# Multiplying the identity by itself in four waits of TensorE, in and before the last network

## The diff under test

A new function issues a number of fp32 products of the 128 by 128 identity with itself into a bank, each overwriting the one before. It is called in four places of TensorE's stream: 12 products after the last output of the attention is turned, 15 after the output projection, 10 ahead of the first product over the mixed tokens, and 10 ahead of the second half's paths. The product that follows in the stream, or nothing, uses the bank; no engine reads what these products leave there.

```diff
+def keep_clock(pe, bank, ident, n):
+    for _ in range(n):
+        pe.matmul(bank[:, 0:P], ident[:, :], ident[:, :], start=True, stop=True)
+
...
             turn_output(UNITS - 1)
+            keep_clock(pe, ps[ACC], ident, 12)
...
                     mm = pe.matmul(ps[4 + h][:, (t % HT) * D:(t % HT + 1) * D], onT[:, t * P:(t + 1) * P],
                                    woT[:, :], start=True, stop=True)
                 mm.then_inc(attn_ready, 1)
+            keep_clock(pe, ps[6], ident, 15)
...
+            keep_clock(pe, ps[6], ident, 10)
             hidden(0)
             scores(0)
...
             turn_paths(0)
+            keep_clock(pe, ps[HID_BANK[0][2]], ident, 10)
             paths(1)
             turn_paths(1)
```

## The computation

```python
x_mixed = _mix(x, mix_kernel)                       # three taps along the tokens
h = jnp.einsum('bsd,pdm->bspm', x_mixed, W1) + b1
stacked_paths = jnp.einsum('bspm,pmd->bspd', h, W2) + b2
scores = jnp.tanh(x_mixed @ Wo1 + bo1) @ Wo2 + bo2
weights = jax.nn.one_hot(jnp.argmax(scores, axis=-1), P, dtype=stacked_paths.dtype)
collapsed = jnp.einsum('bspd,bsp->bsd', stacked_paths, weights)
return _layernorm(x + collapsed, gamma, beta)
```

## Where the time went without the edit

| what | before |
|---|---|
| median time of 3 runs (lowest to highest) | 1507.59 us (1506.46 to 1508.42) |
| the profiled execution's own time, and its span | 1507.72 us, 1506.0 us |
| TensorE busy, share of the span | 94% |
| mean granted TensorE clock | 0.978 |
| last attention's output turned until the last network's first product | 1455.3 to 1459.0 us, clock 0.59 |
| first product over the normed tokens | 1473.3 to 1474.0 us, clock 0.50 |
| the same product for the second half of the tokens | 1478.6 to 1481.5 us, clock 1.00 |
| the paths' second product, second half of the tokens | 1491.8 to 1493.0 us, clock 0.50 |
| last turning of paths | 1498.0 to 1498.7 us, clock 1.00 |

### One profiled run, no edit

The page is one execution under the profiler, slowest core; times in us unless marked ns, Lnnn a source line. Parts: engine busy times, 40 slices in busy tenths (PEclk is TensorE's granted clock), DMA queues, the critical chain, the costliest instruction groups (busy, mean ns, idle before and its releaser), DMA issues. The chain is left out here.

```text
span 1506.0 us, 33442 instructions
## 1 busy us (share of the span) xinstructions
PE 1418.0 (94%) x13683; PEld 589.7 (39%) x13723; DVE 1218.9 (81%) x1655; ACT 1064.1 (71%) x1876; POOL 111.3 (7%) x228
## 2 busy tenths in 40 slices
PE   7999999599889799999999999999999999999976
PEld 3677878444455322222222322322222222222222
DVE  5666556644678899999999999999999999999025
ACT  1411211122255399999999999999999999999962
POOL 0000000300267200000000000000000000000010
PEclk9999999799999899999999999999999999999987
DMA  7822310011110000000000000000000000000000
GB/s 243 284 102 88 119 56 1 22 32 36 45 36 22 14 5 2 2 2 2 2 2 2 2 2 2 2 2 2 2 2 2 2 1 2 2 2 2 2 1 14
DMA packets 31831, 43.53 MB, mean 29 GB/s; under 512 B 4677, under 2 KB 27914, under 8 KB 30794
## 3 DMA queue, kind: packets, MB, share of 16 engines
q1 hardware_dynamic: 31690, 41.53, 8.2%
HBM read 41.00 MB, written 0.52 MB: 28 GB/s over the span
## 5 line engine op out<-in xcount | busy, mean ns | idle before, releaser
L1565 ACT ACTIVATE x_probs<-banks 128x512 f32<-128x512 f32 (+1 forms) x1632 | 876.9, 632 | 30.1 <-PE banks L1466 25.0
L1607 DVE TENSOR_REDUCE x_cmax<-banks 128x2 f32<-128x986 f32 x780 | 859.6, 1176 | 11.8 <-PE banks L1481 10.3
L1499 PE MATMUL banks<-x_probs,v_nat 128*9 128x256 f32 x6464 | 511.6, 384 | 3.0 <-ACT x_probs L1565 0.9
L1466 PE MATMUL banks<-x_qb,kT 64*128 64x512 bf16 (+1 forms) x1632 | 324.2, 379 | 3.7 <-ACT x_probs L1565 3.7
L1481 PE MATMUL banks<-kT,x_qa 64*128 64x493 bf16 x1560 | 300.5, 382 | 6.0 <-DVE x_cmax L1607 5.3
L1481 PEld LDWEIGHTS banks<-kT,x_qa 64*128 64x128 bf16 x1560 | 75.1, 93 | 338.7 <-DVE x_cmax L1607 262.6
L1466 PEld LDWEIGHTS banks<-x_qb,kT 64*128 64x128 bf16 (+1 forms) x1632 | 144.1, 94 | 100.4 <-ACT x_probs L1565 45.3
L1499 PEld LDWEIGHTS banks<-x_probs,v_nat 128*9 128x9 f32 x6464 | 96.9, 88 | 206.3 <-issue 178.5
L496 ACT ACTIVATE a_pr<-a_ms,a_nmax 128x6404 f32<-128x6404 f32 x8 | 45.1, 5644 | 148.4 <-DVE a_nmax L393 148.4
L420 DVE COPY a_pT<-banks 128x512 f32<-128x512 f32 (+1 forms) x104 | 69.0, 670 | 57.7 <-PE banks L305 57.7
L326 PE MATMUL banks<-a_pT,a_ctx 128*128 128x128 f32 (+1 forms) x816 | 109.7, 278 | 4.7 <-DVE a_pT L420 4.7
(11 more groups left out here) (245 smaller groups left out, 910.2 us busy)
## 6 DMA issues: line engine op xcount, KB each, us to landing
a_ms<-in_fside_1xSxS_dram SPq DMA_DIRECT2D x6, 3202.0 KB, 10.4
a_ms<-in_fside_1xSxS_dram SPq DMA_DIRECT2D x10, 512.0 KB, 4.4
a_chunk<-in_ctx_dram SPq DMA_DIRECT2D x12, 256.0 KB, 3.9
p_chunk<-in_ctx_dram SPq DMA_DIRECT2D x12, 256.0 KB, 2.9
a_ms<-in_fside_1xSxS_dram SPq DMA_DIRECT2D x1, 1154.0 KB, 8.0
m_w<-in_L_ffn_w_gate_dram SPq DMA_DIRECT2D x16, 64.0 KB, 1.8
m_w<-in_L_ffn_w_up_dram SPq DMA_DIRECT2D x16, 64.0 KB, 1.9
m_w<-in_L_ffn_w_down_dram SPq DMA_DIRECT2D x16, 64.0 KB, 1.9
```

Of the source, the lines that this page charges most:

```text
L1466: pe.matmul(bank[0:rows, :], kT[half, pair_of(u), kt * P:kt * P + rows], qb[half, u % 2, :], start=True, stop=True).then_inc(ring_ready, 1)
L1499: mm = pe.matmul(ps[ACC][at:at + HD + 1, first:first + n], vn[0:rows, kt, 2 * pair_of(u) + h, :], probs[0:rows, (u * KT + kt) % PB, h, fir ...
L1565: nc.scalar.activation(probs[0:rows, tile % PB, h, :], bank_of(item)[0:rows, :], ACT.Exp).then_inc(ring_done, 1)
L1607: nc.vector.tensor_reduce(cmax[:, u % 2, job // PIECES, job % PIECES, :], big[:, M_BANK + 2 * (n % 2):M_BANK + 2 * (n % 2) + 2, 0:PN], AX_ ...
```

## Timing with the edit

About level: a run takes 0.36% less time than it did.

| what | before | after |
|---|---|---|
| median time (lowest to highest), 7 runs each | 1508.08 us (1506.46 to 1508.57) | 1502.38 us (1501.24 to 1504.12) |
| ratio of the two, 95% interval | | 0.9964 (0.9953 to 0.9976) |
| the profiled execution's own time, and its span | 1507.72 us, 1506.0 us | 1501.24 us, 1499.5 us |
| mean granted TensorE clock | 0.978 | 0.986 |
| TensorE busy | 1418.0 us | 1429.2 us |

The kernel is 5.7 us faster by the medians. TensorE works 11.2 us more and the kernel ends earlier: here the busy time of an engine does not say what the kernel costs. The granted clock is that of TensorE, as a share of full speed. For a stretch it is a mean: the 0.59 of before from 1455.3 to 1459.0 us is 1.00 up to 1455.5 us and 0.50 from 1456.0 us on.

The account below looks back on a forecast made before the run. The last 50 us were taken as one chain between TensorE, ScalarE and VectorE, often at half TensorE clock. Four gains summed to 6.2 us, or 1501.4 us; 1501.8 us was predicted, range 1500.0 to 1504.4 us, 8 times in 10.

Parts of the forecast that it names:

- the four waits of TensorE hold the added products: TensorE's idle 3.75, 4.00, 2.86 and 2.90 us before four late stages just fit products of 3.2, 4.0, 2.7 and 2.7 us.
- the 15 would overrun their wait of 4.00 us: Second wait, after the output projection: 15 products slightly overrun 4.00 us, falling on transposes that VectorE's tiles pace anyway.
- The first stage of the last network: First 3 us of the last network, until VectorE may add: about 1.6 us less if the clock stays high.
- The turning of the normed tokens: Transposing the normed tokens, behind the second wait: about 0.4 us less at the higher clock.
- The first half's product over the mixed tokens: First product over mixed tokens, behind the third wait: 4.37 us becomes the second half's 2.82 us, 1.55 us less.
- The paths' second product: Product for the second half's paths, behind the fourth wait: 5.53 us becomes about 2.8 us, 2.7 us less.
- The terms: Four gains on the chain that ends last: about 1.6, 0.4, 1.55 and 2.7 us, summing to 6.2 us.
- executions in which the clock falls once all the same: Allowance for the clock still falling once in some executions: 1501.8 us taken in place of 1501.4 us.
- The way to a slower kernel: Clock falls in the waits anyway; 47 products at 0.48 us overrun by some 9 us, half on path: 1512 us; slower 0.04.

## Looking back

### Why the prediction was right, and which terms were off

The main cause is the clock that TensorE is granted. Before the change it was 0.50 when four stages of the last network began, each behind a wait of 2.9 to 4.0 us; with the waits filled it stayed at 1.00 up to the last product, and the chain from the last attention output to the last turning of paths shrank from 43.39 to 37.87 us. That it is the clock and not the instructions is shown by a run with as many products in the same places, but each of 9 columns with 8: they filled 0.65 to 0.90 us of each wait, the clock was 0.50 again, and the kernel took 1508.04 us against 1507.97 us of the kernel before. For these four stages the traces show 0.50 behind an idle wait in the kernel before, 0.50 behind one nearly idle with the tiny products, and 1.00 behind a filled one after the change.

Point by point:

- That the four waits of TensorE hold the added products: right, and with more room than forecast. A product was taken as 0.27 us, from an average over products elsewhere in the kernel; back to back it took 0.24 us (12 in 2.84 us, 15 in 3.51 us, 10 in 2.40 us). The forecast that the 15 would overrun their wait of 4.00 us was wrong: 0.64 us of idle time remained. As idle time is left in all four waits, nothing of the cost lies on the path.
- The first stage of the last network, from turning the attention's output to VectorE's first addition of the projected output, forecast 1.6 us less: 1.34 us. The size was off because a new piece came onto the chain. Before, ScalarE's copy of the first half was hidden behind TensorE's slow turning of the second half; after, TensorE waits for it. The chain that ended last goes straight from the turning to the projection before the change (start us, us, what):

```profile
1459.45 1.71 PE banks L1716 x8
...
1461.17 1.93 PE banks L1723 x8
```

and by way of ScalarE after it (L1725 turns, L1801 is the copy, L1732 the projection, L1839 the addition):

```profile
1458.09 0.30 PE banks L1722
1458.39 0.45 PE banks L1725 x4
...
1458.86 0.70 ACT f_onT L1801
1459.56 0.14 issue
1459.70 1.14 PE banks L1732 x8
...
1460.86 0.70 DVE x_sb L1839
```

- In this chain 0.70 us belong to ScalarE, whose copies took 0.69 us before the change as well. The stretch up to VectorE's addition took 4.11 us before and 2.77 us after.
- The turning of the normed tokens, forecast 0.4 us less: 0.14 us. VectorE makes the eight tiles one after another, in 2.35 us before and 2.36 us after, and paces the turning; the eight turnings took 2.48 us before and 2.34 us after.
- The first half's product over the mixed tokens, forecast 1.55 us less: 4.37 us became 2.82 us, 1.55 us as forecast.
- The paths' second product, forecast 2.7 us less: 5.53 us became 3.04 us, 2.49 us. It was taken as about 2.8 us, but VectorE delivers its operands in three parts, and the weight load for the second part waits for VectorE (0.76 us idle, where the product over the mixed tokens has 0.27 us). The first half's paths, with the same wait, had taken 3.04 us at full clock before the change.
- The terms add up to 5.5 us in place of 6.2 us. The median is 1502.38 us in place of 1501.8 us, inside the range of 1500.0 to 1504.4 us.
- The forecast left 0.4 us for executions in which the clock falls once all the same. Of eight more executions of the whole change six took 1501.21 to 1503.02 us, and two 1507.31 and 1507.68 us, about as long as the kernel before (median 1507.44 us beside them), at a mean clock of 0.981 against 0.986. So the gain is not seen in every execution; whether the clock fell in the filled waits there is not shown.
- The way to a slower kernel, that the clock falls although the waits are filled, did not come about in the two traced executions of the whole change, but a part of the change shows a slower kernel. With only the first two waits filled it took 1510.06 us, and 1507.97 us without the change: the two calls won 1.5 us, the clock fell in the open wait behind them, and fell again at the start of the paths' first product, which took 5.30 us and not 3.04 us. The forecast had looked for the loss in products that overrun their waits, at 0.48 us each. That was an estimate from eight records in 1.93 us, over which the mean clock was 0.57; no run shows it, and the run with the third call alone shows 0.43 us at clock 0.50. With the first two waits filled the loss came mostly from stages that the change doesn't touch, and that were at full clock before.

What stays open is why the clock fell behind the marks (the small products that mark each token's chosen path) in two traces, with only the first two waits filled and with only the third filled, and in none of the other six, though the same instructions run there with nearly the same gaps. What is seen to differ is the time at which they run, and what ran some microseconds earlier; no run separates the two. The same may be behind the slower executions of the whole change, of which there is no trace.

### What to carry to other kernels

Where a chain passes between engines, look at the granted clock by stretch, not at its mean: 0.978 over the kernel hid 0.50 in four stages of its end. Here products without use in TensorE's waits paid where they fitted the wait at full clock and where a stage of several microseconds of TensorE's own work lay behind it on the path: 1.34, 1.55 and 2.49 us, against 0.14 us where VectorE paces the stage. Size such products by the back to back rate (0.24 us here, where the average elsewhere gave 0.27 us), and leave out of the gain what the other engines pace. Fill all waits of such a chain or try each subset: with the first two of four filled the kernel was slower than with none (1510.06 against 1507.97 us).

### What was not expected of the hardware

- With the first two waits filled and the third open, the clock fell within that wait of 2.86 us (0.63 in the mean of the stretch), though TensorE had been busy for 2.15 of the 2.30 us ahead of it.
- The clock fell behind a stretch without any long wait: with the first two waits filled TensorE was busy for 1.70 of 2.20 us with the small products around the marks at clock 1.00, and the next 5.3 us, in which it never stood still, had 0.55. The paths' first product then took 5.30 us in place of 3.04 us.
- With only the third wait filled, ten products (twenty records) began at clock 0.50, and it came back to 1.00 before they ended: they took 3.77 us, against 2.40 us at full clock.
